# Bias and statistics of the new tokens moved from step 11 of a turn to step 0 of the next

**Profiler page.** The page is one execution under the profiler, slowest core; times in us unless marked ns, Lnnn a source line. Parts: engine busy times, 40 slices in busy tenths (PEclk is TensorE's granted clock), DMA queues, the critical chain, the costliest instruction groups (busy, mean ns, idle before and its releaser), DMA issues. The chain is left out here.

```text
span 3841.9 us, 80213 instructions
## 1 busy us (share of the span) xinstructions
PE 3521.9 (92%) x28468; PEld 2514.8 (65%) x28468; DVE 2472.8 (64%) x4827; ACT 1713.1 (45%) x3390; POOL 1428.0 (37%) x1302
## 2 busy tenths in 40 slices
PE   6999999999999999999436999989999999999998
PEld 5777777777777777777333565656666666666665
DVE  5787888887888788788655555554445444444443
ACT  3454455454454455455102343444444444444443
POOL 1222222222222222222124555025555555556554
PEclk8787788777787788777558999999999999999999
DMA  2111111111111111110102122222332323323222
GB/s 81 39 40 42 50 39 50 43 40 44 44 40 47 43 40 52 42 37 27 48 13 76 55 71 66 68 67 40 61 62 39 61 39 61 63 36 61 40 39 32
DMA packets 166703, 186.18 MB, mean 48 GB/s; under 512 B 45263, under 2 KB 145711, under 8 KB 162319
## 3 DMA queue, kind: packets, MB, share of 16 engines
q1 hardware_dynamic: 95696, 123.03, 10.0%
q0 software_dynamic: 57472, 48.46, 8.8%
q10 hardware_dynamic: 13262, 10.65, 0.8%
HBM read 107.75 MB, written 67.85 MB: 46 GB/s over the span
## 5 line engine op out<-in xcount | busy, mean ns | idle before, releaser
L1261 DVE SCALAR_TENSOR_TENSOR ffn_hidden<-ffn_up,ffn_silu 128x490 f32<-128x490 f32 (+2 forms) x534 | 358.2, 672 | 810.2 <-ACT ffn_silu L1244 715.4
L674 POOL TENSOR_TENSOR weights<-weights,x_pair 128x400 f32<-128x400 f32 x384 | 395.0, 1029 | 926.9 <-DVE weights L538 681.1
L1244 ACT ACTIVATE ffn_silu<-ffn_gate 128x490 f32<-128x490 f32 (+2 forms) x534 | 310.5, 582 | 716.7 <-PE ffn_up L1212 650.3
L590 DVE RECIPROCAL recip<-x_product 128x200 f32<-128x200 f32 x384 | 535.1, 1393 | 0.0
L1229 PE MATMUL ffn_out<-ffn_w_hi,ffn_hidden_hi 128*126 128x192 f16 (+2 forms) x2124 | 522.5, 246 | 0.0
L1231 PE MATMUL ffn_out<-ffn_w_hi,ffn_hidden_lo 128*126 128x192 f16 (+2 forms) x2124 | 522.4, 246 | 0.1
L1230 PE MATMUL ffn_out<-ffn_w_lo,ffn_hidden_hi 128*126 128x192 f16 (+2 forms) x2124 | 522.3, 246 | 0.0
L1417 POOL DMA_INDIRECT out_rows<-done,kept x256 | 421.0, 1644 | 148.5 <-issue 80.2
L1407 POOL DMA_INDIRECT tokens<-dram_x,ids x256 | 282.3, 1103 | 411.5 <-issue 267.6
L725 PE MATMUL bank<-w_qkv,normed_t 96*128 96x192 f32 (+1 forms) x1024 | 392.4, 546 | 19.0 <-ACT normed_t L379 19.0
L745 PE MATMUL bank<-w_tok,patches 128*128 128x192 f32 x1536 | 346.6, 391 | 17.2 <-DVE ident L503 17.2
(11 more groups left out here) (185 smaller groups left out, 7822.0 us busy)
## 6 DMA issues: line engine op xcount, KB each, us to landing
patches<-in_patches SPq DMA_DIRECT2D x32, 1176.0 KB, 5.2
ffn_raw<-in_w SPq DMA_DIRECT2D x18, 768.0 KB
dram_x_t<-x_t SPq DMA_DIRECT2D x32, 392.0 KB, 2.9
x_t<-dram_x_t SPq DMA_DIRECT2D x24, 512.0 KB
base<-dram_h SPq DMA_DIRECT2D x24, 384.0 KB
out_rows<-sums ACTq DMA_DIRECT2D x24, 384.0 KB
v_held<-v SPq DMA_DIRECT2D x64, 102.0 KB, 2.3
dram_h<-h SPq DMA_DIRECT2D x32, 192.0 KB
```

What stands on the lines that cost most here:

```text
L590: nc.vector.reciprocal(recip[:, n % 2], x_product[:, n % 2]).then_inc(inverted, 1)
L674: nc.gpsimd.tensor_tensor(weights[:, n % 4], weights[:, n % 4], x_pair[:, n % 4, ::-1], ALU.mult)\
L1244: nc.scalar.activation(T.silu[:, m % 2, 0:n], T.gate[m % 2][:, 0:n], ACT.Silu, scale=1.0 / (TOKEN_SCALE * WEIGHT_SCALE)).then_inc(T.silued, 1)
L1261: nc.vector.scalar_tensor_tensor(T.hidden[:, m % 2, 0:n], T.up[m % 2][:, 0:n], HIDDEN_SCALE / (TOKEN_SCALE * WEIGHT_SCALE), T.silu[:, m % ...
```

**Timings so far.**

| | us |
|---|---|
| median of 3 executions | 3803.44 |
| lowest and highest | 3789.05, 3846.33 |
| profiled execution, its time | 3843.7 |
| profiled execution, its span | 3841.9 |
| TensorE busy over the span | 3521.9 (92%) |
| VectorE busy over the span | 2472.8 (64%) |
| ScalarE busy over the span | 1713.1 (45%) |
| GpSimd busy over the span | 1428.0 (37%) |

**Reference program.**

```python
# patches of 64 images (196 per image, 768 values each) become tokens of 192 values
h = einsum('bnd,de->bne', patches, W) + b
# layer norm, without gain or offset
n = (h - mean(h)) / sqrt(var(h) + 1e-5)
# attention: 12 heads of 16, rotary q and k, causal
weights = where(mask, erf(q @ k.T / 4) + 1, 0)
h = h + (weights @ v / max(weights.sum(-1), 1e-6)) @ Wproj.T
# layer norm again, then 8 routed experts (top 2, fixed capacity) and a shared one
h = h + ffn(layernorm(h))
```

**Modification.** VectorE's bias addition and `spread_of(0, ...)` leave the end of step 11 and go into step 0 of the next turn, behind that step's `multiply_x` and ahead of `weigh` for the last pair of the unit before. GpSimd's root for them leaves the place behind step 11's `cross` and goes ahead of step 0's. The numbers waited for are renumbered to fit, and the same operations are executed on the same data.

```diff
+def tokens_filled(kind, u):
+    before = {"pro": "pre", "first": "pro"}.get(kind, "mid")
+    return fills(before, u - 1, TOK[-1])
+
 def token_root(u):
-    return u + 3 if isinstance(u, int) and u <= 0 else 2 * u + 3
+    return u + 2 if isinstance(u, int) and u <= 0 else 2 * u + 1
...
                         if n >= 1:
                             weigh(u, n - 1)
+                    if n == 0 and has_next:
+                        dve.wait_ge(free[TOK[-1] % NB], tokens_filled(kind, u))
+                        nc.vector.tensor_tensor(h_new[prev][:], h_new[prev][:], over(bias[:], [128, 4, D]), ALU.add)\
+                          .then_inc(biased, 1)
+                        dve.wait_ge(biased, u + 2)
+                        spread_of(0, h_new[prev])
                     if n == 0 and has_prev:
                         weigh(u - 1, PAIRS - 1)
...
                     if n == 0 and has_next:
-                        norm(0, token_root(u - 1), h_new[prev], normed, normed_ready)
+                        norm(0, token_root(u), h_new[prev], normed, normed_ready)
...
                     if n == 10 and pairs:
                         outputs(u, 0)
-                    if n == 11 and has_tokens:
-                        dve.wait_ge(free[TOK[-1] % NB], fills(kind, u, TOK[-1]))
-                        nc.vector.tensor_tensor(h_new[slot][:], h_new[slot][:], over(bias[:], [128, 4, D]), ALU.add)\
-                          .then_inc(biased, 1)
-                        dve.wait_ge(biased, u + 3)
-                        spread_of(0, h_new[slot])
...
                 for n in range(PAIRS):
+                    if n == 0 and has_next:
+                        root(0, token_root(u))
                     if pairs:
                         cross(u, n, kind == "first" and n == 0)
-                    if n == 11 and has_tokens:
-                        root(0, token_root(u))
```

**Outcome.** Slower: a run takes 4.3% more time than it did.

The changed kernel takes 3979.27 us (median of 10 executions, 3971.68 to 3996.95) against 3821.29 us for the kernel before (10 executions, the three known ahead of the change among them, 3789.05 to 3846.33). The ratio is 1.0428, with a 95% interval from 1.0387 to 1.0468: slower by 4.3%, or about 158 us. The profiled execution of the changed kernel has a span of 3971.9 us, 130 us more than the one of before, which lies near the slow end of that kernel's range, and a mean granted TensorE clock of 0.838 in place of 0.863.

What follows compares the result with a forecast made beforehand. The prediction took TensorE to set the pace, with VectorE close behind. Fifteen turns of each sort, 15 x 1.5 + 15 x 0.3 = 27 us more, gave 3830 us, with a range from 3798 to 3862.

Steps and rivals of the forecast that it cites:

- TensorE sets the pace and that the change removes nothing: Attention part: TensorE busy 1141 of 1200 us, VectorE 991, following closely; the change removes no operation, only moves 2.87 us.
- VectorE's multiplication of the weights of a unit's last pair (`weigh`) comes 2.1 us later: Turn boundary on VectorE: the 2.87 us chain follows the x product, so this multiplication starts about 745.75 instead of 743.63.
- the q and k product starts 1.5 us later at ordinary boundaries: Boundaries other than the loop's branch: the normed_t copy this product needs moves from 749.41 to about 750.9; fifteen turns.
- a boundary at the loop's branch costs only 0.3 us: Boundary at the loop's branch: the copy at 803.08 shows no wait for VectorE, so 0.3 us was allowed; fifteen turns.
- TensorE has nothing else to do there, so the turn grows by that: Ordinary boundary, TensorE awaiting the normed_t copy: the 1.5 us delay was taken to lengthen the turn by 1.5 us.

Runs made afterwards that it cites:

- the kernel with the 1.9 us delay: The kernel before with two extra VectorE additions into scratch ahead of the last pair's weigh in step 0; 3887.0 us, ratio 1.023.

**Why the prediction was wrong.**

It forecast 3830 us, from 3798 to 3862; the kernel took 3979.27 us, against 3821.29 us.

- That TensorE sets the pace and that the change removes nothing: right. TensorE stays busy for 1111 of 1200 us in the attention part.
- That VectorE's multiplication of the weights of a unit's last pair (`weigh`) comes 2.1 us later, behind ScalarE's copy of the scores: right. It came 1.06 us after that copy and now comes 3.1 us after it, 2.04 us later.
- That the q and k product starts 1.5 us later at ordinary boundaries: right in size. From the end of the score copy to the product it was 8.03 us (750.60 - 742.57) and is 9.58 us (800.07 - 790.49), 1.55 us later. A part of the way there was overlooked: TensorE also waits for VectorE at its last attend, 34.1 us in 20 turns, where it did not wait before.
- That a boundary at the loop's branch costs only 0.3 us: wrong. The wait at the last attend stands at every boundary, 1.43 and 1.98 us in turn.
- "TensorE has nothing else to do there, so the turn grows by that": this step failed. It took the delay for the whole price and put the price of TensorE's clock at nothing, though its own rows show a granted clock of 0.79. The turns grew to 60.7 and 62.2 us in turn, where the turns of before with a half-clock spell of 10.2 us mostly take 54.4 to 54.8 us, because the work behind the delay ran at half clock for twice as long.

The main cause of the 4.3%: VectorE's 2 us delay moves the first q and k product to 6.8 to 7.4 us behind the moment at which TensorE's clock falls at the start of each turn, from 4.6 to 6.4 us in 17 of 21 turns, and then the clock stays at half, 1.2 of 2.4 GHz, for 20.5 us instead of mostly 10.2 us. This is shown from three sides. With only the order of the chain (bias addition and statistics) and of VectorE's x product put back, the kernel took 3798.86 us against 3798.99 us. With half of the delay put into the kernel before, 0.97 us, the product began 5.7 to 6.5 us after the fall in all 21 turns that were read, each of these spells lasted 10.2 us, and nothing was lost (ratio 0.9974). With VectorE left alone and one multiplication of 0.93 us added to TensorE itself in the kernel before, 16 of 20 turns had the 20.5 us spell, and the kernel took 3962.92 us, 4.25% more, for 28 us of work.

How much of a turn's growth is slower work shows in the windows view: two turns of the changed kernel, four of the kernel with the 0.97 us delay, two of the kernel with the one multiplication more:

```profile
800.07:922.94 122.87, 113.97 (x976) 87.19 (x976) 94.90 (x205) 56.56 (x116) 29.42 (x28) 0.74 0.13 41
782.44:1000.95 218.51, 207.16 (x1952) 161.77 (x1953) 190.18 (x413) 113.41 (x232) 57.89 (x56) 0.83 0.14 46
844.37:967.25 122.88, 117.66 (x980) 89.99 (x980) 94.33 (x205) 57.43 (x116) 28.87 (x28) 0.72 0.12 41
```

Per turn the changed kernel takes 61.4 us, 57.0 of them with TensorE busy, and the kernel with the 0.97 us delay 54.6 us, 51.8 of them busy. So of the 6.8 us between them 5.2 us are the same work done more slowly, and 1.6 us are idle time, about as much as the new wait for VectorE. With the one multiplication more and no such wait a turn takes the same 61.4 us, with 58.8 us busy. And with the wait of the changed kernel almost filled by two extra multiplications (4.0 us of it left in place of 34.1) the spells and the turns stayed as long, and the kernel took 4.7% more than before: the wait does not set off the long spell.

Of 1200 us the changed kernel spent 633.2 at half clock and the kernel with the 0.97 us delay 411.5, which is 32.4 and 18.7 us per turn. Of the 13.7 us between them 10.2 us are the longer spell; the rest falls into shorter spells later in the turn. Half of the 13.7 us, 6.8 us, would be lost if all of that work took twice as long at half clock. The Trainium skill, page "TensorE: Matmul & The Clock Gate", section "Terms", puts the penalty of a throttled stretch at about the time in it times the missing share of the clock; by that rule the estimate is the same 6.8 us. The trace has 5.2 us of longer work, so that the rule comes out too high here, and its agreement with the whole 6.8 us is chance. Not all work takes twice as long at half clock: in the kernel with the 1.9 us delay an attend's start follows the one before after 0.52 us at the full clock (1041.99 to 1042.51) and after 0.75 us at half (1043.49 to 1044.24).

The mean loss per turn in the profiled executions is smaller than 6.8 us, 4.15 us, because the kernel before had spells of over 10.2 us too, 17.1 us in 4 of 21 turns and 20.5 us or more in 4 others.

Open stays what exactly the product has to do, and by when. In the whole attention part of all kernels but the one with four extra multiplications, no turn in which the product began up to 6.55 us after the fall had a spell of 20 us, and every turn from 6.62 us on had one. That is read from seven traces of one program and is not a rule for others. Four extra multiplications ahead of the product, 2.93 us of them, ended the spell after 6.8 to 13.7 us in 18 of 21 turns although the product itself came as late as 8.1 to 9.2 us; two did nothing. That an earlier dense stretch can stand in for the product was thus seen, not taken apart.

**What to carry to other kernels.**

Before a delay is priced by its length, look at the granted clock around it: where a loop's clock falls and rises in every pass, a shift of under 1 us of the first dense product behind the fall can cost far more than its length, 6.8 us per pass here for 0.93 us, and a shift of the same size that stays in time can cost nothing. An engine that waits for two things should do first what is ready first, as the chain's input was here, ahead of the multiplication that had to wait for the scores. And a kernel whose pass length jumps between two values, 54.6 and 61.5 us here with 1.9 us of delay on VectorE, may have such a switch in it, even if its average hides that.

**What the runs showed of the hardware.**

In the kernel before and in the changed one, between 400 and 1600 us, TensorE's clock fell to half at the start of every turn with the engine in scores and attends, small matmuls, and it rose only behind the larger products of tokens or of q and k. The fall can come without idle time: in the 3 us ahead of the one at 792.71 us of the changed kernel TensorE was busy for 3.00 us. Other falls had idle time ahead of them: in the 3 us up to 799.2 us in the kernel before it was busy for 2.41 us. In all stretches between such changes the granted clock read 0.50 or 1.00. Being busy alone did not bring the clock back: in two stretches with TensorE busy for 9.63 of 10.2 us, in the kernel before and in the one with one multiplication more, the clock was back at 1.00 afterwards in the first and still at 0.50 in the second, where the product began 0.7 us later after the fall (6.7 against 6.0 us). The Trainium skill, page "TensorE: Matmul & The Clock Gate", section "What's actually happening", says that the default state is throttled and that activity releases the throttle; the trace agrees in that the clock rose behind dense products, and shows a stretch of 10.20 us, from 803.00 us of the changed kernel, in which the engine was busy throughout and the clock stayed at 0.50.

The spread of the kernel before, 3789.05 to 3846.33 us, has the same look: its profiled execution mixes turns of 54.4 us with turns of up to 63.9 us, while the kernel with the 0.97 us delay has turns of 54.1 to 54.8 us from the third on. That the share of long spells makes the spread between executions was not tried.
